# Second hop of a graph network: relation products two steps behind the sums instead of three

### What is the reference?

```python
h = jnp.maximum(_layernorm(x), 0.0)
# two hops
g = h
for _ in range(2):
    msg = jax.ops.segment_sum(norm[:, None] * g[src], dst, num_segments=N)
    g = 0.5 * msg + 0.5 * h
x = x + jnp.maximum(g, 0) @ W.T + b
# relations, two layers with W0 and W1
h = jnp.maximum(_layernorm(x), 0.0)
for W, b in ((W0, b0), (W1, b1)):
    xt = jnp.einsum('ni,rio->rno', h, W)              # 8 relations
    h = jax.ops.segment_sum(jax.nn.relu(xt[edge_type, src] + b), dst, N)
x = x + h
```

### What was edited?

The relation products of a tile come two steps behind its sums. Its normed rows are turned between the two halves of the sums, not at the end of a step, and the loop has one step less. The first visit and the slots for the visits start one step earlier. VectorE makes the gather indices, and so waits for the reloaded records, in step 12.

```diff
@@ -170,10 +170,10 @@
         return True, sum(quads_of(w) - 1 for w in range(which)) + at + 1
 
     def hop_slots():
-        rest = [(i, k) for i in range(SPLIT + 4, TILES) for k in "ABCD"]
+        rest = [(i, k) for i in range(SPLIT + 3, TILES) for k in "ABCD"]
         wanted = TILES - 4
         kept = [rest[j] for j in range(len(rest)) if (j + 1) * wanted // len(rest) > j * wanted // len(rest)]
-        return {slot: t for t, slot in enumerate([(SPLIT + 3, "D")] + kept + [(TILES, "C"), (TILES + 3, "E"),
+        return {slot: t for t, slot in enumerate([(SPLIT + 2, "D")] + kept + [(TILES, "D"), (TILES + 3, "E"),
                                                                              (TILES + 3, "F")])}
 
     HOP_SLOTS = hop_slots()
@@ -1275,25 +1275,31 @@
                     if (i, k) in HOP_SLOTS:
                         parted_visit(HOP_SLOTS[i, k])
 
-                for i in range(TILES + 3):
+                for i in range(TILES + 2):
                     if i < TILES:
                         dense_visits("hop2")(i, (0,))
                         slot(i, "A")
+                    if i >= 2:
+                        pe.wait_ge(S["hop2", "normed_ready"], i - 1)
+                        pe.wait_ge(S["hop2", "turned_copied"], i - 1)
+                        for k in range(KB):
+                            mm = pe.transpose(normed_ps["hop2"][:, k, :], normed[:, i % 2, k * P:(k + 1) * P], ident[:])
+                        mm.then_inc(S["hop2", "normed_turned"], 1)
+                    if i < TILES:
                         dense_visits("hop2")(i, (1,))
                         slot(i, "B")
                     if 1 <= i <= TILES:
-                        hop2_turn(i - 1, 0)
-                    if i >= 3:
-                        pe.wait_ge(S["hop2", "normed_copied"], i)
+                        pe.wait_ge(S["hop2", "normed_copied"], i + 1)
+                        turn("hop2", halves, i - 1)
+                    if i >= 2:
+                        pe.wait_ge(S["hop2", "normed_copied"], i + 1)
                         for g in range(REL // 2):
-                            pe.wait_ge(S["hop2", "y_added"], (i - 3) * (REL // 2) + g + 2)
+                            pe.wait_ge(S["hop2", "y_added"], (i - 2) * (REL // 2) + g + 2)
                             for k in range(KB):
-                                mm = pe.matmul(hop_bank(i - 3, g)[:], normed_t[:, k, :],
+                                mm = pe.matmul(hop_bank(i - 2, g)[:], normed_t[:, k, :],
                                                relw[:, k, 2 * g:2 * g + 2, :], start=(k == 0), stop=(k == KB - 1))
                             mm.then_inc(S["hop2", "y_ready"], 1)
                     slot(i, "C")
-                    if 2 <= i < TILES + 2:
-                        turn_normed("hop2", i - 2, i % 2)
                     if 1 <= i <= TILES:
                         rows_product("hop2", i - 1, columns(hopw_t))
                     slot(i, "D")
@@ -1515,16 +1521,16 @@
                         act.wait_ge(agg_ready, v + 1)
                         nc.scalar.copy(ht(v), early_acc).then_inc(agg_free, 1)
 
-                for i in range(TILES + 3):
+                for i in range(TILES + 2):
                     slot(i, "A")
+                    if i >= 2:
+                        copy_normed("hop2", i - 2)
                     slot(i, "B")
                     if 1 <= i <= TILES:
                         copy_turned("hop2", KB, i - 1)
-                    if i >= 3:
-                        finish_relations("hop2", "rel1", i - 3, y_sb)
+                    if i >= 2:
+                        finish_relations("hop2", "rel1", i - 2, y_sb)
                     slot(i, "C")
-                    if 2 <= i < TILES + 2:
-                        copy_normed("hop2", i - 2)
                     if 1 <= i <= TILES:
                         root("hop2", i - 1)
                     slot(i, "D")
@@ -2179,18 +2185,18 @@
                     if (i, k) in HOP_SLOTS:
                         parted_onehots(HOP_SLOTS[i, k])
 
-                for i in range(TILES + 3):
+                for i in range(TILES + 2):
                     slot(i, "A")
                     slot(i, "B")
                     if i < TILES:
                         hop2_rows(i, i % 2)
                     slot(i, "C")
-                    if i >= 3:
-                        relations("hop2", i - 3, y_sb, hop_bank)
+                    if i >= 2:
+                        relations("hop2", i - 2, y_sb, hop_bank)
                     slot(i, "D")
                     if 1 <= i <= TILES:
                         hop2_product(i - 1, (i - 1) % 2)
-                    if i == 5:
+                    if i == 12:
                         dve.wait_ge(s_srt, 16)
                         index_relations(ALL_CHUNKS)
                 slot(TILES + 3, "E")
```

### Where does the old version spend its time?

The page is one execution under the profiler, slowest core; times in us unless marked ns, Lnnn a source line. Parts: engine busy times, 40 slices in busy tenths (PEclk is TensorE's granted clock), DMA queues, the critical chain, the costliest instruction groups (busy, mean ns, idle before and its releaser), DMA issues.

```text
span 2764.1 us, 33928 instructions
## 1 busy us (share of the span) xinstructions
PE 2453.4 (89%) x12568; PEld 1887.7 (68%) x12569; DVE 1259.9 (46%) x2740; ACT 596.9 (22%) x1767; POOL 1296.8 (47%) x1500
## 2 busy tenths in 40 slices
PE   6799999999979999999979999999799877787666
PEld 4588888888855658888757777777556555554444
DVE  7778788788658661111223333233334322332221
ACT  0355565555510130000012111011111100110000
POOL 2000000000032777777740027777677677777776
PEclk9899999999989999999989999999999988998888
DMA  3022222222235654555434455554566544454443
GB/s 92 19 108 90 91 89 102 96 90 91 108 115 194 222 168 136 154 157 156 140 115 144 145 164 180 166 157 144 169 169 171 154 133 134 140 155 121 118 116 100
DMA packets 137117, 367.34 MB, mean 133 GB/s; under 512 B 39008, under 2 KB 51406, under 8 KB 136938
## 3 DMA queue, kind: packets, MB, share of 16 engines
q1 hardware_dynamic: 49828, 194.94, 20.4%
q0 software_dynamic: 54544, 114.01, 15.9%
q10 hardware_dynamic: 32566, 56.07, 5.5%
HBM read 246.10 MB, written 118.80 MB: 132 GB/s over the span
## 4 chain that ended last, share of the span: by engine, by line
POOL 36%; PE 36%; issue 14%; DVE 10%; DMA 2%; ACT 2%; DVEq 0%; POOLq 0%; SPq 0%; ACTq 0%
POOL gathered L878 16%; POOL edges_parted L855 15%; PE agg L1177 7%; PE agg L1055 6%; POOL t_sb L878 5%; PE y L1291 4%; PE y L1026 4%; PE y L985 3%; PE agg L1256 3%; PE prod L978 2%; DVE gathered L1681 2%; PE y L1256 2%; ACT gathered L1402 1%; PE y L1029 1%; PE agg L935 1%
## 5 line engine op out<-in xcount | busy, mean ns | idle before, releaser
L878 POOL DMA_INDIRECT gathered<-table_rel,idx_rel x612 | 596.3, 974 | 210.9 <-issue 183.1
L1256 PE MATMUL agg<-gathered,stream 128*128 128x256 f32 x1582 | 432.2, 429 | 177.4 <-DMA gathered<-table_rel,idx_rel 174.7
L1256 PEld LDWEIGHTS agg<-gathered,stream 128*128 128x128 f32 x1582 | 328.4, 214 | 274.7 <-issue 208.1
L855 POOL DMA_INDIRECT edges_parted<-edges,gathered x416 | 402.7, 968 | 137.8 <-issue 136.9
L1177 PE MATMUL agg<-t_sb,stream 128*128 128x256 f32 (+1 forms) x1875 | 378.7, 363 | 10.3 <-DMA stream<-counts_dense 10.0
L1177 PE MATMUL agg<-gathered,stream 128*128 128x256 f32 (+1 forms) x1875 | 382.1, 363 | 1.4 <-DVEq L2068 1.4
L878 POOL DMA_INDIRECT t_sb<-table_rel,idx_rel x244 | 238.1, 976 | 280.0 <-DMA table_rel<-y_sb 206.0
L1177 PEld LDWEIGHTS agg<-t_sb,stream 128*128 128x128 f32 (+1 forms) x1875 | 300.2, 160 | 85.1 <-issue 12.2
L1177 PEld LDWEIGHTS agg<-gathered,stream 128*128 128x128 f32 (+1 forms) x1875 | 300.8, 160 | 74.8 <-DVEq L2068 1.8
L1055 PE MATMUL agg<-h_sb,stream 128*128 128x257 f32 x1250 | 336.1, 393 | 0.0
L794 POOL IOTA gathered<- 128x416 f32 x1 | 0.5, 483 | 670.7 <-PE agg L1044 670.7
(11 more groups left out here) (251 smaller groups left out, 2664.0 us busy)
## 6 DMA issues: line engine op xcount, KB each, us to landing
table_rel<-y_sb ACTq DMA_DIRECT2D x200, 256.0 KB, 3.3
stream<-weights_dense SPq DMA_DIRECT2D x50, 832.0 KB
stream<-counts_dense SPq DMA_DIRECT2D x50, 800.0 KB, 4.5
stream<-weights_dense SPq DMA_DIRECT2D x50, 768.0 KB, 4.4
weights_dense<-stream SPq DMA_DIRECT2D x25, 832.0 KB, 3.4
weights_dense<-stream SPq DMA_DIRECT2D x25, 768.0 KB, 3.2
counts_dense<-t_sb SPq DMA_DIRECT2D x25, 416.0 KB, 4.0
gathered<-table_rel,idx_rel POOLq DMA_INDIRECT x612, 2.8
```

What stands on the lines that cost most here:

```text
L855: pool.indirect_dma_start(parted_dram, bass.IndirectOffsetOnAxis(ap=spot[:, c:c + 1], axis=0), edges[:, c, :], None).then_inc(s_sorted, 16)
L878: pool.indirect_dma_start(rows_at(u, k), None, tables[RELS[which // 2]][0:REL * P * (TILES if which % 2 else SPLIT)], bass.IndirectOffsetO ...
L1256: mm = pe.matmul(to, hot[:, c - first, :], rows_at(u, c % QUAD), start=c == lo, stop=c == hi - 1)
```

### How long did it take before?

| | before |
|---|---|
| median of 3 runs | 2763.16 us (2759.89 to 2766.13) |
| profiled execution, its own time | 2765.97 us |
| its span | 2764.1 us |
| PE (TensorE matmul) busy | 2453.4 us, 89% |
| POOL (GpSimd) busy | 1296.8 us, 47% |
| DVE (VectorE) busy | 1259.9 us, 46% |
| ACT (ScalarE) busy | 596.9 us, 22% |
| chain that ended last | POOL 36%, PE 36%, issue 14%, DVE 10% |

### What happened to the run time?

The edit saved 1.3% of the run time.

| | before | after |
|---|---|---|
| median | 2764.55 us (4 runs) | 2728.84 us (4 runs, 2727.41 to 2731.52) |
| ratio, 95% interval | | 0.9869 [0.9856, 0.9882] |
| span of the profiled execution | 2764.1 us | 2725.6 us |
| chain that ended last | POOL 36%, PE 36%, issue 14% | PE 54%, POOL 23%, issue 9% |

A forecast was written before the change was run, and what follows sets the result against it. GpSimd's gathers were taken to set the end, started by the stores of tiles 13 and 24. A 15 us stall plus 11 us of waits and tail move the last gathers 26 us, giving 2737 us, range 2728 to 2752.

The forecast's parts named there:

- the sum: Tile 24's store: 15 us of stall plus 11 us of gather waits and tail, from 1957.0 to near 1931 us.
- The last 612 gathers set the end and move with the store of tile 24.: Second hop's end: GpSimd gathers almost without a gap, 1957 to 2757 us, and moves forward by 26 us as a block.
- VectorE's wait for the reloaded edge records costs TensorE 15 us.: Step 5: VectorE stands 25.4 us, TensorE behind it 15.0 us; waiting in step 12 moves both table stores 15 us forward.
- Tile 13's store comes about 12 us earlier: Before the first 244 gathers: a 10.8 us pair of sum halves and a small product go; gathers start near 1605 us.
- Waits for gathers and a shorter tail give 11 us more.: TensorE before tile 24's store: most of 14.1 us of gather waits and some of the tail go, put at 11 us.
- TensorE's work up to tile 24 is unchanged.: TensorE before tile 24's store: the same work, less the 15 us stall and 11 us of gather waits and tail.
- The normed rows, turned between the halves, are ready in time.: Each step: VectorE's and ScalarE's chain, 3 to 4 us, fits in about 5.6 us of the first half of the sums.
- the feared way to a slower kernel: Normed-row chain takes 7 us or more, TensorE stands over 1.3 us in 25 steps, end near 2770 us; slower: 0.05.

### Why was the prediction right, with one term left out?

The main cause is that TensorE stood and ran slow 35 us less before the last table store of the second hop. Between 1296 us and that store its idle time fell from 35.6 to 8.7 us and its busy time, for almost the same work, from 625.4 to 617.3 us; its granted clock was 1.00 in every stretch after, and 0.59 or 0.97 to 0.99 in five of seven before. The store landed at 1921.5 us instead of 1957.0, and the 612 gathers behind it, which fill GpSimd to the end, moved forward as a block. The median fell by 35.7 us to 2728.84 us (ratio 0.9869, interval 0.9856 to 0.9882); forecast were 2737 us, 26 us less than before, with 2728 to 2752 as the range. So the direction and the mechanism were right and the size was short: the sum gave 26 us for the store, which moved by 35.5. The time is 8 us below the forecast and inside the range by 0.8 us, which it owes to the width of the range.

- *The last 612 gathers set the end and move with the store of tile 24.* Right: the first of them started 35.5 us earlier, the last 37.5 us, and GpSimd still stood 8.7 us for that store. That gathers set the end from the middle of the second hop on goes too far, though: from 1769.4 us to the store the chain after runs mostly over TensorE's matmuls.
- *VectorE's wait for the reloaded edge records costs TensorE 15 us.* Right for the standing, short for the store: with that wait alone moved from step 5 to step 12 the store landed 18.5 us earlier and the kernel took 0.9936 of its time (0.9915 to 0.9957). Idle time fell by 14.9 us; the other 3.6 us are busy time, and 2.1 us of it are the four matmuls behind the wait, which took 3.78 us before, where a quarter of sixteen's 6.87 us is 1.7 (about 1 us more is five fewer matmuls at the edges of the stretch).
- *Tile 13's store comes about 12 us earlier because one pair of sum halves and a product are off its way, so the gathers start near 1605 us.* Right: with the wait alone moved the first gather started at 1615.1 us, with the whole change at 1602.1 us, 13.0 us apart.
- *Waits for gathers and a shorter tail give 11 us more.* Near in sum, 11.9 us, but not in its parts: the waits for gathers gave 12.4 us (14.1 to 1.7), and the shorter tail nothing that can be seen, as idle time other than the wait for the records and these waits was 6.5 us before and 7.0 us after.
- *TensorE's work up to tile 24 is unchanged.* This is the step that was mis-sized. The work is the same but not its time: busy time fell by 8.1 us, a term that the sum of 15 and 11 us did not have. The sum counted the time that TensorE stands and put the slow matmuls behind a standing at nothing. With 15.0 and 11.9 us these 8.1 us make up the 35.0 us.
- *The normed rows, turned between the halves, are ready in time.* Right. This is one step after (timeline; start us, us, what): the product at 1407.67, the last VectorE write of the normed rows, and the turning:

```profile
1407.67 1.03 PE L978 MATMUL prod<-hopw_t,turned 128*128 128x256 f32 x4
...
1408.54 5.78 PE L1177 MATMUL agg<-gathered,stream 128*128 128x256 f32 x26
...
1411.16 0.40 DVE L1756 TENSOR_SCALAR normed<-post2n,small 128x256 f32<-128x256 f32 x1
...
1414.15 0.38 PE L1286 MATMUL turn_ps<-ident,normed 128*128 128x128 f32 x2
```

  From the product's end at 1408.70 to the rows at 1411.56 are 2.9 us (3 to 4 were estimated), and the half of the sums covers them with 2.6 us to spare. TensorE waits for them in no step (twice, for 0.5 us, it waits for ScalarE's copy of them once turned), so the feared way to a slower kernel, TensorE standing in each step for these rows, did not open.

That more counts than the earlier store of tile 13 was shown by putting the visits of the second hop back nearly into their old slots, with all else as after: the first gather started at 1602.8 us, but GpSimd stood 14.2 us for free places among the 24 buffers of gathered rows, TensorE waited 10.2 us for gathers again, and the kernel took 2737.88 us (0.9898, 0.9878 to 0.9918). About 8 of the 36 us, by ratios whose intervals overlap a little, hang on visits that start a step earlier and lie further apart. And the two parts overlap: the shallower loop alone, with the wait left in step 5, took 0.9911 (0.9890 to 0.9932) and moved the store by 22.9 us; the wait cost TensorE only 8.7 us of standing in it, since its products came to the wait later.

### What carries over to other kernels?

Find the event that starts the long serial part at the end (here a table store in front of 612 back-to-back gathers) and count, on the engine that leads to it, the idle time and the slow busy time ahead of that event: that sum is about what can be won there (26.9 and 8.1 us of the 35.0 here). When a producer that fills a small ring of buffers starts earlier, move its consumers with it and spread them at its pace; here the lead was otherwise lost to a full ring (14.2 us) and most of the waits came back. Put a wait for a far result where the result is long there, and don't add up two repairs of one standing engine (here 18.5 and 22.9 us apart, 35.5 us together).

### What did the runs show of the hardware?

Not counted in the forecast was that the longer standings of TensorE also made the work behind them longer. Granted clock in stretches of the kernel before (columns as in the stretches above; the clock is the third number from the end):

```profile
1690.00:1700.00 10.00, 8.10 (x30) 6.88 (x31) 0.25 (x1) 0.37 (x1) 7.56 (x9) 0.83 0.37 105
1730.00:1740.00 10.00, 7.10 (x25) 5.97 (x26) 0.58 (x2) 0.37 (x1) 7.63 (x8) 0.83 0.36 105
1810.00:1820.00 10.00, 6.58 (x23) 5.18 (x23) 0.58 (x1) 0.37 (x1) 7.56 (x9) 0.83 0.35 101
1420.00:1440.00 20.00, 5.07 (x9) 2.71 (x10) 4.93 (x9) 2.34 (x4) 4.97 (x6) 0.57 0.24 84
...
1770.00:1780.00 10.00, 8.13 (x38) 6.88 (x37) 2.36 (x4) 0.37 (x1) 7.57 (x9) 1.00 0.38 107
...
1426.00:1431.00 5.00, 0.00 (x0) 0.00 (x0) 0.00 (x0) 0.00 (x0) 0.60 (x1) 0.50 0.50 169
1431.00:1436.00 5.00, 1.07 (x2) 0.55 (x3) 3.84 (x7) 0.69 (x2) 0.00 (x0) 0.50 0.02 7
1436.00:1441.00 5.00, 5.00 (x14) 3.04 (x13) 1.52 (x4) 2.21 (x4) 0.00 (x0) 0.62 0.42 157
```

In the first four TensorE had stood, 2.9, 3.3 and 3.4 us for a gather and 15.0 us for the records; after the change all four read 1.00. A value between is a mean of the two levels, 1.00 (2.4 GHz) and 0.50 (1.2 GHz): in the first row the clock read 0.50 from 1693 to 1695 us and 1.00 from 1696 us on. Not every standing did it: the fifth row holds a wait of 1.9 us for a gather and reads 1.00. The last three rows show the wait for the records: the clock read 0.50 from 1426 to 1436 us, after TensorE had stood since 1420 us, and it stayed low into the work behind it: the four matmuls at 1434.93 took 3.78 us, where sixteen take 6.87 us at the full clock. Over all, busy time before the store was 8.1 us longer than after the change (0.4 us of it, by estimate, are the two more matmuls at 0.22 us); 3.6 us went with the wait for the records alone. The Trainium skill (TensorE: Matmul & The Clock Gate, Part 1) says that the array gets 1.2 GHz when it has been idle and 2.4 GHz when it has been busy; the trace agrees, with 0.50 behind the standing and 1.00 in the full stretches.
